# Mixture-of-experts routing in a Macaron layer: rows gathered by slot and scattered by token, in place of rows scattered by slot and gathered by token

## What was changed

The route block no longer scatters rows. It stores the normalised rows in token order (`rows_dram`), and clears `done`, now one row for each token and choice. For each of the 8192 slots it computes which token and choice fill it: a token's slot is cut into a high part (one of 64) and a low part (one of 128), each is turned into a one-hot row in bf16, and 64 matmuls, one for each tile of 128 tokens and choice, sum over the tokens the token's place in its tile and the number of the tile. Nine small DVE operations turn the sum into two lists, `fetch` and `send`. In the expert block GpSimd gathers the input rows of each step by `fetch` (into one of three x buffers) and scatters each result tile by `send`. The qkv and combine blocks read `done` with plain contiguous transfers; combine has four buffers and stores from ScalarE's queue, qkv three x buffers and two sets of split halves, and its loops are written out.

```diff
...
+            rows = done_dram.rearrange("(c p q) d -> c p q d", p=P, q=4)
+            per = rows.shape[0] // NBLK
+            for i in range(NBLK):
+                for c in range(i * per, (i + 1) * per):
+                    sp.dma_start(rows[c], g["zeros"][:].unsqueeze(1).to_broadcast([P, 4, D])).then_inc(cleared, 16)
+                sp.wait_ge(normed, i + 1)
+                sp.dma_start(tiles(rows_dram, i), x[:, i * TPB:(i + 1) * TPB, :]).then_inc(rows_out, 16)
+            sp.wait_ge(cleared, 16 * rows.shape[0])
+            sp.wait_ge(rows_out, 16 * NBLK)
...
-            pool.wait_ge(cleared, 16 * (NE * CAP // (4 * P)))
-
-            for j in range(TOPK):
-                pool.wait_ge(placed, j + 1)
-                for i in range(NT):
-                    nc.gpsimd.indirect_dma_start(
-                        out=slots_dram, out_offset=bass.IndirectOffsetOnAxis(ap=put[:, j, i:i + 1], axis=0),
-                        in_=x[:, i, :], in_offset=None, bounds_check=NE * CAP - 1, oob_is_err=False)\
-                        .then_inc(scattered, 16)
-            pool.wait_ge(scattered, 16 * TOPK * NT)
...
+                done(nc.vector.tensor_copy(put[:], loc[:]))
+                done(nc.vector.tensor_scalar(put[:], put[:], P - 1, None, ALU.bitwise_and))
+                done(nc.vector.tensor_copy(low[:, j], put[:]))
+                done(nc.vector.tensor_tensor(high[:, j], loc[:], low[:, j], ALU.subtract))
+
+            def mark(j, h):
+
+                own = slice(h * NP, (h + 1) * NP)
+                nc.vector.tensor_tensor(is_high[j][:, own], high[:, j, own].unsqueeze(2).to_broadcast([P, NP, SLOTT]),
+                                        highs.unsqueeze(1).to_broadcast([P, NP, SLOTT]), ALU.is_equal)\
+                    .then_inc(high_marked, 1)
+                nc.vector.tensor_tensor(is_low[j][:, own], low[:, j, own].unsqueeze(2).to_broadcast([P, NP, P]),
+                                        lows.unsqueeze(1).to_broadcast([P, NP, P]), ALU.is_equal).then_inc(low_marked, 1)
+                dve.wait_ge(high_marked, PIECES * j + h + 1)
+                nc.vector.tensor_tensor(of_slot[j][:, own, 1], is_high[j][:, own],
+                                        nth[:, j * NT + h * NP:j * NT + (h + 1) * NP].unsqueeze(2)
+                                        .to_broadcast([P, NP, SLOTT]), ALU.mult).then_inc(nth_ready, 1)
+
...
+                dve.wait_ge(listed, 1)
...
+                done(nc.vector.scalar_tensor_tensor(out=row[:], in0=nths[:], scalar=float(P), in1=line_ps,
...
+                done(nc.vector.scalar_tensor_tensor(out=dest[:], in0=row[:], scalar=-float(P), in1=empty[:],
+                                                    op0=ALU.add, op1=ALU.add))
+                done(nc.vector.scalar_tensor_tensor(out=row[:], in0=row[:], scalar=-float(P), in1=second[:],
...
+                done(nc.vector.tensor_copy(g["fetch"][:], row[:]))
+                done(nc.vector.tensor_copy(g["send"][:], dest[:]))
...
             place_all(0)
+            for h in range(PIECES):
+                mark(0, h)
             choose(1)
             done(nc.vector.tensor_tensor(m[:], best[:, 0, :], best[:, 1, :], ALU.add))
             done(nc.vector.reciprocal(m[:], m[:]))
-            dve.wait_ge(placed, 1)
             place_all(1)
+            for h in range(PIECES):
+                mark(1, h)
+            list_slots()
...
+            for j in range(TOPK):
+                for h in range(PIECES):
+                    own = slice(h * NP, (h + 1) * NP)
+                    act.wait_ge(high_marked, PIECES * j + h + 1)
+                    nc.scalar.activation(of_slot[j][:, own, 0], is_high[j][:, own], ACT.Copy, scale=line)\
+                        .then_inc(line_ready, 1)
...
+                for h in range(PIECES):
+                    pe.wait_ge(low_marked, PIECES * j + h + 1)
+                    pe.wait_ge(nth_ready, PIECES * j + h + 1)
+                    pe.wait_ge(line_ready, PIECES * j + h + 1)
+                    for i in range(h * NP, (h + 1) * NP):
+                        ins = nc.tensor.matmul(slot_ps[:].rearrange("p a c -> p (a c)"), is_low[j][:, i, :],
+                                               of_slot[j][:, i].rearrange("p a c -> p (a c)"),
+                                               start=(j == 0 and i == 0), stop=(j == TOPK - 1 and i == NT - 1))
+            ins.then_inc(listed, 1)
...
-        x = r.sb("x", [P, TPB, D])
+        NX = 3
+        x = [r.sb(f"x{b}", [P, TPB, D]) for b in range(NX)]
...
-            def load_x(i):
-                on(sp, "xT_ps_ready", KD * i)
-                sp.dma_start(x[:], tiles(slots_dram, i)).then_inc(s["x_in"], 16)
...
+            for e in range(NE):
+                load_w1(e)
+                load_b1(e)
+                load_w2(e)
+                load_b2(e)
...
                 low_part(nc.gpsimd, low, raw, high).then_inc(s[f"{n}_split"], 1)
 
+            def fetch(i):
+
+                on(pool, "xT_ps_ready", KD * (i - NX + 1))
+                for j in range(TPB):
+                    c = i * TPB + j
+                    nc.gpsimd.indirect_dma_start(
+                        out=x[i % NX][:, j, :], out_offset=None, in_=rows_dram,
+                        in_offset=bass.IndirectOffsetOnAxis(ap=g["fetch"][:, c:c + 1], axis=0),
+                        bounds_check=TOK - 1, oob_is_err=True).then_inc(x_in[i % NX], 16)
+
+            def send(i):
+
+                for j in range(TPB):
+                    c = i * TPB + j
+                    pool.wait_ge(s["y_ready"], c + 1)
+                    nc.gpsimd.indirect_dma_start(
+                        out=done_dram, out_offset=bass.IndirectOffsetOnAxis(ap=g["send"][:, c:c + 1], axis=0),
+                        in_=y[i % 2][:, j, :], in_offset=None, bounds_check=TOPK * TOK - 1, oob_is_err=False)\
+                        .then_inc(stored[i % 2], 16)
+
+            fetch(0)
             split(0, "w2", w2, w2s, "y_ps_ready", TPB * HPE)
-            for e in range(1, NE):
-                split(e, "w1", w1, w1s, "h_ps_ready", EM * HPE)
-                split(e, "w2", w2, w2s, "y_ps_ready", TPB * HPE)
+            fetch(1)
+            fetch(2)
+            for i in range(STEPS):
+                e = i // HPE + 1
+                if e < NE:
+                    if i % HPE == 0:
+                        split(e, "w1", w1, w1s, "h_ps_ready", EM * HPE)
+                    else:
+                        split(e, "w2", w2, w2s, "y_ps_ready", TPB * HPE)
+                if i + NX < STEPS:
+                    fetch(i + NX)
+                send(i)
 
...
         NB = 4
...
+        x = [r.sb(f"x{b}", [P, TPB, D]) for b in range(NB)]
+        got = [r.sb(f"got{b}", [P, TOPK, TPB, D]) for b in range(NB)]
...
             def load(i):
...
+                if i >= NB:
+                    sp.wait_ge(stored[i % NB], 16 * (i // NB))
+                sp.dma_start(x[i % NB][:], tiles(x_in, i)).then_inc(x_loaded[i % NB], 16)
+                for j in range(TOPK):
+                    sp.dma_start(got[i % NB][:, j], tiles(done_dram, j * NBLK + i)).then_inc(fetched[i % NB], 16)
...
-        def _(pool):
-
-            for i in range(NT):
-                if i >= NB:
-                    pool.wait_ge(added, 2 * (i - NB + 1))
-                for j in range(TOPK):
-                    c = j * NT + i
-                    nc.gpsimd.indirect_dma_start(
-                        out=got[j][i % NB][:], out_offset=None, in_=done_dram,
-                        in_offset=bass.IndirectOffsetOnAxis(ap=g["take"][:, c:c + 1], axis=0),
-                        bounds_check=NE * CAP - 1, oob_is_err=True).then_inc(fetched[i % NB], 16)
+                load(i)
...
+        @block.scalar
+        def _(act):
+            for i in range(NBLK):
+                act.wait_ge(added, TOPK * TPB * (i + 1))
+                act.dma_start(tiles(x_out, i), x[i % NB][:]).then_inc(stored[i % NB], 16)
...
+        NB = 3
+        x = [r.sb(f"x{b}", [P, TPB, D]) for b in range(NB)]
...
+            def load(i):
+                if i >= NB:
+                    sp.wait_ge(x_stored[i % NB], 16 * (i // NB))
+                    sp.wait_ge(s["ln"], LN_OPS * (i - NB + 1))
+                sp.dma_start(x[i % NB][:], tiles(x_in, i)).then_inc(x_loaded[i % NB], 16)
+                for j in range(TOPK):
+                    sp.dma_start(got[i % NB][:, j], tiles(done_dram, j * NBLK + i)).then_inc(fetched[i % NB], 16)
...
+                sp.dma_start(tiles(x_out, i), x[i % NB][:]).then_inc(x_stored[i % NB], 16)
 
             store_x(0)
-            for lo, hi, b in PARTS:
-                with sp.Fori(lo, hi) as i:
+            for i in range(NBLK):
+                if i + 2 < NBLK:
+                    load(i + 2)
+                if i < LAST:
                     store_x(i + 1)
-                    store(i, b)
-            store(LAST, 1)
-            sp.wait_ge(x_stored, 16 * NBLK)
+                store(i, i // BPB)
...
-            def fetch(i):
```

(136 more changed lines are left out.)

79 lines of the change are left out of this document (29 added, 50 removed).

## The program it belongs to

```python
logits = xf @ gate_w.T                       # xf: 4096 x 256, 8 experts
scores = softmax(logits)
topv, topi = top_k(scores, 2)
gates = topv / sum(topv)
# loc: how many tokens chose this expert earlier (all first choices ahead of all second ones)
valid = loc < cap                            # cap = 1024
flat_idx = where(valid, topi * cap + loc, 0)
disp = zeros(8 * cap, 256).at[flat_idx].add(xf * valid)
h = relu(einsum('ecd,ehd->ech', disp, fc1_w) + fc1_b)
eo = einsum('ech,ehd->ecd', h, fc2_w) + fc2_b
out = sum(eo[flat_idx] * (gates * valid)[:, :, None], axis=1)
...
x = x + 0.5 * moe(layernorm(x))
x = x + attention(layernorm(x))
x = x + 0.5 * moe(layernorm(x))
```

## The kernel as it stood

| what | value |
|---|---|
| timed runs, median (lowest to highest) | 3531.55 us (3524.32 to 3533.88) |
| profiled execution, its own time | 3534.07 us |
| profiled execution, span | 3532.3 us |
| busy: PE, DVE, ACT, POOL | 75%, 55%, 49%, 39% |
| first route block, first to last work on GpSimd | 1566.1 to 1708.0 us |
| second route block, first work on GpSimd | 2889.8 us |
| first expert block: first weights split by the DVE | 1722.0 us |
| expert block: weight splits of successive experts start on GpSimd at | 1797.0, 1844.8, 1892.2, 1940.0 us: 47.5 us for two steps |
| first qkv block: first indirect gather, first rstd | 2112.8, 2133.8 us |
| last result of the second expert block, first gather of combine | 3435.7, 3440.2 us |

### One profiled run, no edit

One profiled execution on the slowest core, in us unless ns is written; L12 is line 12 of the kernel. 1 busy time (PEld: TensorE's weight loads), 2 busy tenths in 40 slices (PEclk: granted clock), 3 DMA queues, 4 the chain that ended last, 5 costly groups with the idle time before them and its releaser, 6 DMA issues. The chain is left out here.

```text
span 3532.3 us, 54470 instructions
## 1 busy us (share of the span) xinstructions
PE 2661.1 (75%) x20433; PEld 2178.8 (62%) x20496; DVE 1926.6 (55%) x3112; ACT 1719.7 (49%) x3174; POOL 1378.0 (39%) x744
## 2 busy tenths in 40 slices
PE   0598957888888887982499984558888872499980
PEld 0497825666666666972388874446666662488880
DVE  8753318888888895543233325546666652233323
ACT  1343428888989984420244431235555530244430
POOL 7110019888988881114522325200000004522327
PEclk9798979999999998985699996789999975799995
DMA  6111642223333121132233225665555542232225
GB/s 230 50 47 54 207 93 65 55 75 85 86 74 83 39 50 66 43 133 88 95 99 94 75 86 176 204 141 108 109 115 109 105 150 87 94 99 82 79 80 178
DMA packets 288926, 352.13 MB, mean 100 GB/s; under 512 B 29733, under 2 KB 230222, under 8 KB 286004
## 3 DMA queue, kind: packets, MB, share of 16 engines
q1 hardware_dynamic: 272708, 313.62, 32.9%
q0 software_dynamic: 12288, 31.60, 2.8%
q10 hardware_dynamic: 3696, 3.67, 0.3%
HBM read 234.11 MB, written 116.40 MB: 99 GB/s over the span
## 5 line engine op out<-in xcount | busy, mean ns | idle before, releaser
L909 POOL TENSOR_TENSOR mam_dBu<-mam_Bq,mam_dtu 128x1024 f32<-128x1024 f32 x256 | 604.3, 2391 | 39.7 <-DVE mam_h L1070 21.7
L1070 DVE TENSOR_TENSOR_SCAN mam_h<-mam_dA_ps,mam_h_last,mam_dBu 128x512 f32<-128x512 f32 x384 | 466.1, 1264 | 63.4 <-ACT mam_dA_ps L969 44.4
L1167 PE MATMUL mam_hT_ps<-g_ident,mam_h 128*128 128x128 f32 x2048 | 331.8, 298 | 74.9 <-ACT mam_hT L982 72.2
L969 ACT ACTIVATE mam_dA_ps<-mam_dt,g_neg_A 128x512 f32<-128x512 f32 x512 | 364.7, 712 | 21.2 <-DVE mam_h L1070 19.6
L1167 PEld LDWEIGHTS mam_hT_ps<-g_ident,mam_h 128*128 128x128 f32 x2048 | 273.4, 196 | 164.7 <-ACT mam_hT L982 118.9
L1610 ACT ACTIVATE expert_hid_high<-expert_h_ps,expert_b 128x512 fp32r<-128x512 f32 x256 | 176.5, 689 | 366.9 <-PE expert_h_ps L95 344.3
L982 ACT COPY mam_hT<-mam_hT_ps 128x512 f32<-128x512 f32 x512 | 307.6, 602 | 63.0 <-PE mam_hT_ps L1167 62.7
L99 DVE TENSOR_TENSOR expert_hid_low<-expert_h_ps,expert_hid_high 128x512 fp32r<-128x512 f32 x256 | 177.1, 692 | 233.9 <-ACT expert_h_ps L1610 233.9
L2205 ACT ACTIVATE att_probs<-att_S_ps,att_shift 128x256 f32<-128x256 f32 x512 | 201.0, 475 | 190.2 <-DVE att_shift L2113 188.4
L93 PE MATMUL expert_y_ps<-expert_w_high,expert_hid_high 128*128 128x256 f32 x1024 | 287.1, 280 | 0.0
L94 PE MATMUL expert_y_ps<-expert_w_high,expert_hid_low 128*128 128x256 f32 x1024 | 284.6, 278 | 0.0
(11 more groups left out here) (295 smaller groups left out, 6698.0 us busy)
## 6 DMA issues: line engine op xcount, KB each, us to landing
mam_Bq<-bc_T SPq DMA_DIRECT2D x32, 1024.0 KB, 12.7
att_Kw<-k_parts SPq DMA_DIRECT2D x128, 256.0 KB, 4.8
proj_T<-inp_o SPq DMA_DIRECT2D x16, 1024.0 KB, 6.9
slots<-g_zeros SPq DMA_DIRECT2D x32, 512.0 KB, 7.8
expert_w<-in_fc_T_dram SPq DMA_DIRECT2D x16, 1024.0 KB, 6.7
expert_x<-slots SPq DMA_DIRECT2D x32, 512.0 KB, 4.9
expert_w<-in_fc_dram SPq DMA_DIRECT2D x16, 1024.0 KB, 9.2
done<-expert_y SPq DMA_DIRECT2D x32, 512.0 KB, 3.2
```

What stands on the lines that cost most here:

```text
L909: nc.gpsimd.tensor_tensor(dBu[b // 2 % NB][:], Bq[q][:, m:m + 2, :], dtu[:, k:k + 1, :].to_broadcast([P, 2, BLK]), ALU.mult)\
L969: nc.scalar.activation(dA_ps[b % NA][:], dt[c % 2][:, k, :], ACT.Exp, scale=g["neg_A"][:, k, st:st + 1]).then_inc(s["dA_ready"], 1)
L1070: nc.vector.tensor_tensor_scan(h[U % NH][:, m, :], dA_ps[b % NA][:], dBu[b // 2 % NB][:, m % 2, :], first, ALU.mult, ALU.add).then_inc(s[" ...
L1167: t = nc.tensor.transpose(hT_ps[e % NP][:, j * P:(j + 1) * P], flat[:, tile * QS + j::NTB], g["ident"][:])
```

## A guess before measuring

The prediction took TensorE to wait for GpSimd where the change acts. From 3531.5 us it took 96 (routing), 35 (last combine) and 42 (projection), and added 4 (experts) and 3 (barrier): 3365 us, range 3335 to 3400.

## Timing with the edit

The kernel now needs 5.7% less time.

The changed kernel takes 3327.61 us (median, 3321.89 to 3331.55) against 3529.24 us: a ratio of 0.943, 95% interval 0.941 to 0.945, some 202 us faster.

The account below looks back on a forecast made before the run.

Parts of the forecast that it names:

- Routing: Both routing blocks: products replace the scatters, lists ready near 1661 instead of 1709, 48 us saved each, 96 in all.
- Experts: Expert blocks: GpSimd's 18.8 us of work fits each 23.7 us step, TensorE stays the limit; 4 us added in all.
- The charge itself: Expert blocks: 2 us added per block for the first fetch of input rows.
- Last combine: Final combine block: 16 MB at 361 GB/s, about 57 us with head and tail instead of 92.3; 35 us saved.
- Projection block: Projection (qkv) block: doubled buffers give steps of some 16 us and a 10 us earlier start; 212 to 170, 42 saved.
- the extra barrier: A barrier that the change adds, claimed to take 3 us back.
- The rival that I gave: Expert blocks: indirect transfers at 2.6 us make steps 29 us, cost 170 us over 32 steps, ending near 3537.

## Afterwards

### Why the prediction was right on the cause and missed the time

**Main cause of the gain.** The routing blocks lost 54.5 and 54.6 us, 109.1 of 208.3, because GpSimd no longer issues 64 scatters there, 1.28 us apart. In the 82 us that they took, TensorE worked 2.1 us, the DVE 8.4 and ScalarE none, and for the last 71 GpSimd was the only engine at work. Leaving out half of the scatters in the old kernel, and nothing else, took 43.4 us off each routing block and 89.5 us off the kernel (3437.7 against 3527.2 us). The change puts 256 indirect transfers, gathers and scatters, into the expert blocks, and they cost little there: GpSimd has 205 us of waits for results, and TensorE is busy without a gap in the body of the block.

**Routing: right, and 6.5 us a block short.** I forecast that the lists of rows would cost less than the scatters they replace, by 48 us a block, from the end of the scatters to the end of the lists. That part measured 48.1 (141.9 to 93.8 us after the first rstd). I priced the one-hot marks, products and lists at 24 us, and they took 23.1. What I left out was the stretch behind the last scatter: 7.0 us until the first weight load, against 0.5 with no scatters in the block. With half of the scatters it was 4.5.

**Experts: the step that failed.** I wrote that TensorE stays the limit of the expert blocks at 23.7 us a step and charged 4 us for both blocks; they got 23.2 us shorter. TensorE's own step is 22.8 us. (The starts that I took 23.7 from are 47.7 us apart on the mean for two steps, not 47.5.) In every second step it had been waiting for its input rows x, since that 512 KB load stood behind 2 MB of weights in the same queue. Moving that load ahead of the weights in the old kernel took 26.6 us off (ratio 0.992, interval 0.991 to 0.994) and left no wait. The waits were in the trace of before, 9.3 us in the body of the first block and 11.8 in that of the second; I had taken the spacing of the steps for TensorE's rate without looking at its waits. So the gathers were not needed for this gain, and the forecast did not have it. These 27 us of difference, with 13 of routing, are what put the time, 3327.6 us, below the range that I gave around 3365, 3335 to 3400; the last combine added 4, and the projection block gave 6.5 back.

The charge itself, 2 us a block for the first fetch, was right. Next to the old kernel with that load moved ahead (374.2 and 373.5 us a block) the changed one's blocks are 2.3 us longer each (376.5 and 375.8). The first rows of x reach TensorE 10.1 us after the first weight load is issued (1655.5 to 1665.6) and had taken 6.6 (1715.0 to 1721.6); four gathers, issued one after another, take from 1656.4 to 1661.6 to go out.

**Last combine: right, 35 us forecast, 39.0 measured.** The block ran at 311 GB/s where I had taken 361, but with less around it. With plain reads, two buffers and one queue it gained 20.3 us; the four buffers and the second queue gave the other 18.7. I had not split the gain.

**Projection block: 39 us forecast with the extra barrier, 32.5 measured.** Its length after the change was right: I gave it 170 us, and from its first load to the first work of the attention block it took 167.3 (2045.2 to 2212.5). Its length before was not. I took 212 us from a window that starts 13 us ahead of the block's first work, and the block took 202.2 (2111.1 to 2313.3). The steps were to take 16 us, and they settled at 18.3.

I named three things that held this block: one x buffer, one set of split halves, and the gathers. Going back to one x buffer made it 18.5 us longer, so the first is shown. The other 14.0 us are left for the gathers by subtraction, with the rest of the rewriting; no run shows them alone. A single set of halves cost nothing in the changed kernel (3325.7 us against 3327.6). What sets the new step is open. Moving the k stores to ScalarE's queue made the block 13.8 us longer, while the DVE's waits for the experts' rows grew from 40.8 to 56.4 us.

**The rest.** The extra barrier cannot be told apart: from the last row of the first experts to the first work of the next block it was 3.8 us before (2107.3 to 2111.1) and 6.2 after (2039.05 to 2045.21), where the end of the sends is in it too. The 4.9 us gained ahead of the first routing block lie in code that was not changed. Over all traces of this case that stretch took 1559.5 to 1566.1 us, so they are no part of the explanation. The rival that I gave, indirect transfers 2.6 us apart beside busy engines instead of 1.3, did not come: four gathers in a row are 1.3 us apart there, and the transfers took 1.00 and 1.03 us on the mean. Two sums in the forecast are slightly off and change nothing: GpSimd's work in a step comes to 18.6 us and not 18.8, and the rival's end to 3535 and not 3537.

### What to carry to other kernels

Price a stage in which one engine issues transfers one by one by count times spacing, and ask whether they could be issued in a stage where that engine waits: here 256 of them went there for the price of 23 us of lists a block. Before a step's length is taken as an engine's rate, list that engine's waits: a small load that stands behind large ones in one queue cost 27 us here and needed one load moved. A wait that is removed may only move: with the single set of halves 57 us of ScalarE's waits for stores came back, 28 us of the DVE's waits for loads went, and the time stayed the same. And the stretch that a change is priced against has to start where the block starts: 10 us of this forecast's projection block were not in it.

### What the runs showed of the hardware

- Between the last of a train of indirect scatters and the first load of the next block lay 7.0 us with 64 scatters in the block and 4.5 with 32. In the changed kernel, with none in the block, it was 0.5 us from the DVE's last operation to that load.
- Stores of 256 KB took SP 0.6 to 2.4 us each to issue in the changed kernel's projection block, those of k mostly about 1.2, at a mean DMA share of 0.67. With a second queue sharing the work single stores on SP took up to 3.9 us (q) and 9.8 us (x), and the block became slower. What sets this rate is open.
- In the second expert block of the kernel before, the granted clock of TensorE was 0.77 over the 5 us that hold a wait of 2.8 us and 0.89 over the next 5, between stretches at 1.00. The step took 27.6 us, 4.8 more than one without a wait.
- A DVE operation with a broadcast operand and bf16 output took 1.22 us for 1024 elements a partition and 2.28 for 2048. The fp32 operation of the kernel before took 2.29 for 2048, and bf16 inputs did not make the shorter one faster (1.22 against 1.23 from fp32).
